# A graph layer, a linear-attention mixer and a gated MLP on one core: the input stage spread out, and three items per mixing turn, two per MLP turn

## The diff under test

The input stage: SP loads only four groups of x at the start; the other three follow the stores of groups 0, 1 and 2, and the weights follow those of groups 3 to 6, three at a time. The counts' store comes ahead of the first stores, their reload and the load of `srcL` come behind them. DVE takes group 0's moments ahead of its work on the edges. The square root's table is loaded by a dummy activation ahead of the first moments, and the square root for the next group moves from behind the third tile of a group to behind the sixth. The tables of the items and the split of the first 768 bias columns are cut into parts that stand between the groups on DVE; the split of the other 1032 columns goes to POOL, one step at the end of a group. The loops: `ITEMS_A` becomes 3 and `ITEMS_B` 2.

```diff
-ITEMS_A, ITEMS_B, ITEMS_2 = 2, 3, 5
+ITEMS_A, ITEMS_B, ITEMS_2 = 3, 2, 5
+X_FIRST = 4
...
-            for g in range(GROUP):
+            def load(g):
...
+            for g in range(X_FIRST):
+                load(g)
...
+                if g == 0:
+                    e.wait_ge(d_ck, 16)
+                    e.dma_start(tv[:], ck_d.partition_broadcast(P)).then_inc(d_ck, 16)
+                    e.wait_ge(v_dst, 1)
+                    e.dma_start(srcx, srcL).then_inc(d_src, 16)
+                if g + X_FIRST < TILES // GROUP:
+                    load(g + X_FIRST)
+                else:
+                    for a, b in loads[3 * (g + X_FIRST - GROUP):3 * (g + X_FIRST - GROUP) + 3]:
+                        e.dma_start(a[:] if not isinstance(a, bass.AP) else a, b).then_inc(d_w, 16)
...
+            e.wait_ge(s_const, 1)
+            e.wait_ge(d_bias, 16 * 6)
+            rest_step(0)
+            rest_step(1)
             for i in range(TILES):
-                u = i % GROUP
+                g, u = divmod(i, GROUP)
                 if u in LOW_POOL:
                     e.wait_ge(a_hi, i + 1)
                     e.tensor_tensor(xhl[:, u, C:2 * C], xb[:, u, :], xhl[:, u, 0:C], ALU.subtract).then_inc(p_low, 1)
+                elif u == GROUP - 1 and g < 6:
+                    rest_step(g + 2)
+            e.sem_inc(s_gb2, 1)
...
+            moments(0)
             e.wait_ge(d_edges, 32)
...
             for g in range(TILES // GROUP):
                 if g + 1 < TILES // GROUP:
                     moments(g + 1)
+                if g == 1:
+                    e.wait_ge(d_bias, 16 * 6)
+                    step(e.tensor_tensor(bias_f[:, C:2 * C], bias_f[:, C:2 * C], b2_f[:], ALU.add))
+                    split_gb(0)
+                if g == 2:
+                    table_start()
+                if 3 <= g < 6:
+                    table_starts(g - 3)
+                if g == 5:
+                    step(e.tensor_scalar(tv[:], tf, -float(P), float((TILES - 1) * P), ALU.mult, ALU.add))
+                    e.sem_inc(s_tab, 1)
                 for i in range(g * GROUP, (g + 1) * GROUP):
                     u = i % GROUP
+                    if g == 1 and u == 4:
+                        split_gb(1)
+                        step(e.tensor_copy(bias[:, 0:3 * C], gbs))
+                        e.sem_inc(s_gb2, 1)
+                    if 2 <= g < 5 and u == 4:
+                        table_steps(g - 2)
...
+            e.activation(sd[:, 0:1], epsb[:, 0:1], ACT.Sqrt, bias=epsb[:, 0:1]).then_inc(a_sd, 1)
...
-                if u == 2 and g + 1 < TILES // GROUP:
+                if u == 5 and g + 1 < TILES // GROUP:
                     spread(g + 1)
```

More of the change, by code:

```diff
@@ L55 @@
 LOW_POOL = (0, 1, 2, 3, 4)
+X_FIRST = 4
+WALKS = ((0, ITEMS_A), (ITEMS_A * TILES, ITEMS_B), (0, ITEMS_2))
 def rows(t):
@@ L717, in _, with moments @@
             step(e.tensor_scalar(vmask[:], itf[:], float(N), None, ALU.is_lt))
+            def moments(g):
+                e.wait_ge(d_x[g], X_IN)
+                for i in range(g * GROUP, (g + 1) * GROUP):
+                    e.bn_stats(st6[:, i, :], res[:, i, :]).then_inc(v_st, 1)
+                for i in range(g * GROUP, (g + 1) * GROUP):
+                    e.wait_ge(v_st, i + 1)
+                    e.bn_aggr(mv[:, i, :], st6[:, i, :]).then_inc(v_var, 1)
+                e.wait_ge(v_var, (g + 1) * GROUP)
+                of = slice(g * GROUP, (g + 1) * GROUP)
+                e.wait_ge(a_sd, g + 2)
+                step(e.reciprocal(rstd[:, of], sd[:, of]))
+                e.scalar_tensor_tensor(shift[:, of], mv[:, of, 0], -1.0, rstd[:, of], ALU.mult, ALU.mult).then_inc(v_scale, 1)
+            moments(0)
             e.wait_ge(d_edges, 32)
@@ L736, in _ @@
             e.sem_inc(s_free, 1)
[L738 to L749, removed]
@@ L751, in _, with table_start, of_item, table_steps @@
-            moments(0)
+            def table_start():
+                e.wait_ge(d_ck, 32)
+                step(e.tensor_tensor(tf, ikf[:], tv[:], ALU.subtract))
+                step(e.memset(lastf, 1.0))
+                step(e.tensor_tensor(lastf[:, 0:ITEMS - 1], tf[0:1, 1:ITEMS], tf[0:1, 0:ITEMS - 1], ALU.subtract))
+            def of_item(a, first, nu):
+                return a[:, first:first + nu * TILES].rearrange("p (b u) -> p b u", u=nu)
+            def table_steps(n):
+                first, nu = WALKS[n]
+                ts, ls = of_item(tf[0:1], first, nu), of_item(lastf, first, nu)
+                step(e.tensor_copy(fw, ts[:, :, 0]))
+                for u in range(nu):
+                    step(e.scalar_tensor_tensor(fw, ls[:, :, u], float(64 << u), fw, ALU.mult, ALU.add))
+                step(e.tensor_copy(words[:, n, :], fw))
@@ new lines, in table_starts @@
+            def table_starts(n):
+                first, nu = WALKS[n]
+                ls = of_item(lastf, first, nu)
+                step(e.tensor_scalar(fw, of_item(tv[0:1], first, nu)[:, :, 0], float(sum(256 << u for u in range(nu))), None, ALU.add))
+                for u in range(nu):
+                    step(e.scalar_tensor_tensor(fw, ls[:, :, u], -float(256 << u), fw, ALU.mult, ALU.add))
+                step(e.tensor_copy(words[:, 3 + n, :], fw))
+            gbs, gbt = bias_f[:, 0:3 * C], S[0:3].rearrange("p a b c -> p (a b c)")[:, 0:3 * C].bitcast(BF16)
@@ L752, in _, with split_gb @@
+            def split_gb(n):
+                step(e.tensor_copy(gbt, gbs))
+                step(e.scalar_tensor_tensor(gbs, gbt, minus[:, n:n + 1], gbs, ALU.mult, ALU.add))
             for g in range(TILES // GROUP):
@@ L763, in _ @@
                                       ).then_inc(v_xnT, 1)
[L765 to L773, removed]
-                step(e.tensor_copy(words[:, n, :], fw))
-                step(e.tensor_scalar(fw, tv[0:1, first:first + nu * TILES].rearrange("p (b u) -> p b u", u=nu)[:, :, 0],
-                                     float(sum(256 << u for u in range(nu))), None, ALU.add))
-                for u in range(nu):
-                    step(e.scalar_tensor_tensor(fw, ls[:, :, u], -float(256 << u), fw, ALU.mult, ALU.add))
-                step(e.tensor_copy(words[:, 3 + n, :], fw))
-            step(e.tensor_scalar(tv[:], tf, -float(P), float((TILES - 1) * P), ALU.mult, ALU.add))
-            e.sem_inc(s_tab, 1)
             def split(line_step, parts, left, t):
@@ L789, in split @@
                     line_step(e.tensor_copy(to, of))
-            e.wait_ge(d_bias, 16 * 6)
-            step(e.tensor_tensor(bias_f[:, C:2 * C], bias_f[:, C:2 * C], b2_f[:], ALU.add))
-            a, b = slice(0, 3 * C), slice(3 * C, BIAS)
-            split(step, [(bias[:, a], bias_f[:, a])], bias_f[:, a], bias_t[:, 0:3 * C])
-            split(step, [(fb1, bias_f[:, 3 * C:3 * C + HID].rearrange("q (p j) -> q j p", j=HJ)),
-                         (fbg, bias_f[:, 3 * C + HID:])], bias_f[:, b], bias_t[:])
-            e.sem_inc(s_gb2, 1)
+            e.wait_ge(s_gb2, 2)
             step(e.memset(xnS, 0.0))
@@ L1382, in _ @@
             e.wait_ge(v_xnT, TILES // 2)
-            e.wait_ge(s_gb2, 1)
+            e.wait_ge(s_gb2, 2)
             def clear(a):
```

23 lines of the change are left out of this document (16 added, 7 removed).

## The program it belongs to

```python
xn = layernorm(x)                                    # 6250 nodes x 256
x = x + gnn(xn, edges) + mix(xn)
x = x + ffn(layernorm(x))                            # 1024 hidden, 8 experts, top one per node

# gnn: two SAGE layers over 100000 edges, sorted by dst
msg = x[src]; agg = segment_sum(msg, dst); cnt = segment_sum(1, dst)
h = relu(agg / max(cnt, 1) @ W1l.T + b1 + x @ W1r.T)  # the second layer: without the relu

# mix: linear attention over all nodes, 8 heads of 32
q, k, v = split(x @ Wqkv.T); q = elu(q) + 1; k = elu(k) + 1
kv = sum over nodes of k outer v; z = 1 / (q . ksum + eps)
x1 = layernorm(q kv z + x) * g1 + b1
out = layernorm(gelu(x1 @ W1.T + b1) @ W2.T + b2 + x1) * g2 + b2
```

## Baseline

| | |
|---|---|
| median of 3 runs | 2484.32 us (2483.02 to 2484.54) |
| profiled execution | 2482.55 us, its span 2480.7 us |
| busy | PE 78%, POOL 68%, DVE 46%, ACT 23% of the span |
| mean granted clock of PE | 0.881 of full speed |
| chain that ended last | PE 41%, POOL 29%, issue 13%, DVE 5%, ACT 4% |

### Profiler output for the unedited kernel

The page is one execution under the profiler, slowest core; times in us unless marked ns, Lnnn a source line. Parts: engine busy times, 40 slices in busy tenths (PEclk is TensorE's granted clock), DMA queues, the critical chain, the costliest instruction groups (busy, mean ns, idle before and its releaser), DMA issues.

```text
span 2480.7 us, 41713 instructions
## 1 busy us (share of the span) xinstructions
PE 1929.8 (78%) x9589; PEld 1190.1 (48%) x9590; DVE 1146.6 (46%) x3193; ACT 560.6 (23%) x1269; POOL 1690.5 (68%) x1751
## 2 busy tenths in 40 slices
PE   3599999888887767666999999786764543679998
PEld 1266666555555444333455555443332211368886
DVE  5544444567766655444655555443332221252221
ACT  5555555422221111110222222111110000101110
POOL 2677767777777777775777777777777777254442
PEclk9999999989998888777999999887776665789999
DMA  5444444444444444443454545454444333235551
GB/s 177 141 125 129 121 121 127 127 132 127 126 126 126 126 124 125 119 119 104 153 175 154 166 157 174 135 160 130 148 129 134 114 117 105 97 136 167 163 166 65
DMA packets 155421, 332.58 MB, mean 134 GB/s; under 512 B 35285, under 2 KB 89527, under 8 KB 155349
## 3 DMA queue, kind: packets, MB, share of 16 engines
q0 software_dynamic: 85824, 248.21, 34.1%
q10 hardware_dynamic: 42630, 58.35, 6.8%
q1 hardware_dynamic: 26898, 25.33, 3.2%
HBM read 273.97 MB, written 58.72 MB: 134 GB/s over the span
## 4 chain that ended last, share of the span: by engine, by line
PE 41%; POOL 29%; issue 13%; DVE 5%; ACT 4%; DMA 3%; POOLq 1%; DVEq 1%; ACTq 1%; SPq 1%
POOL big L657 28%; PE bank L524 15%; PE bank L1633 8%; PE bank L1401 7%; PE bank L1621 2%; PE bank L1407 2%; PE bank L1431 1%; PE bank L1426 1%; PE bank L1556 1%; DMA mbuf<-qT_d 1%; DMA big<-hh_d,edges 1%; PE bank L1474 1%; SPq L552 1%; POOL big L667 1%; POOLq L654 1%
## 5 line engine op out<-in xcount | busy, mean ns | idle before, releaser
L657 POOL DMA_INDIRECT big<-xh_d,edges x782 | 783.4, 1002 | 254.4 <-issue 230.5
L657 POOL DMA_INDIRECT big<-hh_d,edges x782 | 749.8, 959 | 256.0 <-issue 231.7
L1401 PE MATMUL bank<-big,S 128*128 x1960 | 592.2, 429 | 246.8 <-SPq L589 223.4
L804 DVE SCALAR_TENSOR_TENSOR S<-edges,tv,iota 128x512 f16<-128x512 f16 x490 | 365.5, 752 | 454.6 <-PE bank L1401 302.6
L1401 PEld LDWEIGHTS bank<-big,S 128*128 128x128 f16 x1960 | 204.5, 104 | 536.9 <-issue 392.7
L1399 PE MATMUL bank<-ones,S 128*128 128x1 f16 x980 | 166.6, 170 | 114.4 <-SPq L589 109.6
L524 PE MATMUL bank<-turned,x1T 128*128 128x512 f32 x392 | 194.4, 618 | 0.0
L1399 PEld LDWEIGHTS bank<-ones,S 128*128 128x128 f16 x980 | 95.7, 98 | 130.1 <-SPq L589 121.8
L678 POOL DMA_INDIRECT out_dram<-big,node_s x56 | 57.0, 1018 | 147.0 <-DVE big L1137 140.4
L1329 ACT ACTIVATE x1T<-bank 128x256 f32<-128x256 f32 x49 | 18.8, 383 | 528.8 <-PE bank L1407 528.8
L1137 DVE SCALAR_TENSOR_TENSOR big<-bank,prob_s,res 128x256 f32<-128x256 f32 x56 | 27.1, 484 | 180.7 <-PE bank L1635 180.7
(11 more groups left out here) (222 smaller groups left out, 2931.1 us busy)
## 6 DMA issues: line engine op xcount, KB each, us to landing
hx_d<-mbuf ACTq DMA_DIRECT2D x49, 512.0 KB
big<-xh_d,edges POOLq DMA_INDIRECT x782
big<-hh_d,edges POOLq DMA_INDIRECT x782
big<-in_fwd_dram SPq DMA_DIRECT2D x8, 1024.0 KB, 6.0
xh_d<-big SPq DMA_DIRECT2D x49, 128.0 KB, 1.8
qT_d<-abuf ACTq DMA_DIRECT2D x49, 128.0 KB
hh_d<-HL ACTq DMA_DIRECT2D x49, 128.0 KB
mbuf<-qT_d ACTq DMA_DIRECT2D x49, 128.0 KB
```

The lines of the kernel that those rows point to most:

```text
L657: e.indirect_dma_start(G[:, r, n % SC, :], None, table, bass.IndirectOffsetOnAxis(ap=srcx[:, n:n + 1], axis=0)).then_inc(d_g[r], 16)
L804: VI.done(e.scalar_tensor_tensor(S[:, walk.u, :, :], dst[:, bass.ds(c * SC, SC)].unsqueeze(2).to_broadcast([P, SC, P]), tv[:, bass.ds(k, 1 ...
L1401: ins = e.matmul(AGG[:], S[:, walk.u, j, :], G[:, bass.ds(slot, 1), j, :].rearrange("p a c -> p (a c)"), start=False, stop=False, skip_gro ...
```

## Measured

Change in run time: -0.55%.

| | kernel before | changed kernel |
|---|---|---|
| median of 5 runs, us | 2483.0 (2480.5 to 2484.5) | **2468.3** (2466.7 to 2471.8) |
| ratio to before, 95% interval | 1 | **0.9945** [0.9931, 0.9960] |
| span of the profiled execution, us | 2480.7 | 2464.9 |
| first gather | 88.42 | 95.11 |
| first gather of layer 2 | 1138.71 | 1124.27 |

The changed kernel is 0.55% faster: 14.7 us, where 7.2 were forecast. The time is inside the range and on the forecast side, but the gain is twice the forecast, and the way there isn't the forecast one. Between the first gathers of layer 2 the two traces are 14.4 us apart, and only 1.4 us come behind that point. The 14.4 are three terms: the gathers start 6.7 us **later**, they take 21.3 us less from the first to the end of the last (1032.2 before, 1010.9 now), and from there to layer 2 it is 0.2 us more.

A forecast was written before the change was run, and what follows sets the result against it. POOL's gathers were taken to bound layer 1, with PE tighter in the mixing loop. Gains of 2.3, 2.7, 8.5 and 2.0 us make 15.5, less 8.3 given back: 2484.3 - 7.2 = 2477 us, range 2461 to 2495.

The forecast's parts named there:

- Input stage: Before the gathers: 16.0 us gap goes, 13.6 us of delays come; first gather at 86.1, a gain of 2.3 us.
- unpriced loss: Input stage: DVE's two-input steps and POOL's long bias steps may hold each other up; bound a loss of 4 us.
- Bias steps off the gathers: First gathers: four slowed beside DVE's bias steps return to normal length, a gain of 2.7 us.
- Mixing loop: Three items a turn: POOL sets the pace, 8.5 us of waits on PE go, the gathers take 554 us.
- The 375 us in the bound for PE: Mixing loop: base of PE's upper bound, 375 + 49 x 2.5 + 11 x 4.4 = 546 us.
- MLP loop: Two items a turn: DVE's turn 8.75 us, an end 3.3 us, first to last sum 450 us.
- End of the layer: Layer 1's end: last item starts some 2 us behind the last sum, layer 2 begins at 1131.5, 7.2 us earlier.
- 8.3 are given back because DVE, no longer POOL, ends the layer: Layer 1's end: of 15.5 us gained in the parts, 8.3 are lost because DVE ends the layer.
- all that any rebalancing of the loops can free on POOL: Both loops: POOL's true waits, 10.5 us, are the most that rebalancing can free.
- Slower rival: MLP loop: PE cools while waiting for queries, turns of 9.25 us, loop 24 us longer, 2501 us; chance 0.2.
- describes just this: MLP loop: the skill's rule that a loop with compute shorter than its DMA wait loses the clock each turn.
- Faster rival: Input stage keeps its gain, gathers start at 79 and stay the bound; layer ends 22.6 us earlier, 2462 us; chance 0.2.

The follow-up runs named there:

- e3_rest_dve: The changed kernel with POOL's bias steps taken off it and put back on DVE behind the tables: 2467.0 us.
- e12_half_stats: The changed kernel with both sets of statistics in an MLP-loop turn taken over the first 128 of 256 columns only: 2470.4 us, ratio 0.9944.
- e2_input: The changed kernel with two items in the mixing loop and three in the MLP loop, as before: 2477.9 us, ratio 0.9979.

## Review

### Why the prediction was right, step by step

The time fell into the range because errors of opposite sign, 12 and 20 us, met; that is luck in part, and the gain was 14.7 us where 7.2 were forecast. The forecast put layer 2 at 1131.5, it came at 1124.3: the first gather 9.0 later than forecast, the mixing loop 3.3 longer, the MLP loop 13 shorter, its end 6.5 shorter.

- **Input stage: wrong** (a gain of 2.3 forecast, a loss of 6.7 measured; outside 82 to 90). Two terms failed. "DVE now begins its moments where the edge work began, at 7.72": they begin at 11.24, since the first group of x isn't there before, so the first tile gained 2.4 and not 5.9. And the delays, forecast as 13.6 us, were 19.5 (83.17 - 15.04 less six groups of 8.1). Their places were right: ACT waits for transposes at the end of the second, fourth and sixth group. Their size lacked POOL's hold on DVE, which the text had named as an unpriced loss: three shifts of 1.08 to 1.21 us, 3.8 us at the first gather by e3_rest_dve. The other 2 us have no experiment of their own. The rule of the Trainium skill ("SBUF — State Buffer", section "SBUF: two separate sides"), that a DVE operation with two SBUF inputs and a GpSimd operation that reads SBUF exclude each other for the whole instruction, whichever is first, fits to 0.03 us in all three: the first of these shifts ends at 45.75, POOL's step at 45.72.
- **Bias steps off the gathers: right**, a little smaller. The four gathers of 1.32 to 2.11 us before, the last of them in the earlier trace rows, were the seventh to the tenth; over 0.946 each they cost 2.7 us together, and 0.2 now. The first 98 gathers together lost 5.2 us and before 7.1: 1.9 in place of 2.7.
- **Mixing loop: right.** The 375 us in the bound for PE stand in no row, but PE wasn't the bound: no waits of POOL on PE; 430 gathers take 557.3 us (554 forecast), and the first sum comes 20.0 us behind the last of them (20).
- **MLP loop: right in kind, 13 us too long.** The turn is 8.6 (8.75 forecast; of its bounds 8.57 and 8.78, the upper one should be 9.50 - 0.75 = 8.75 by the earlier trace rows): 48 x 0.15 = 7. The nine ends cost 3.0 in the mean, not 3.3; the first two turns are short, 6.8 and 7.6. From the first sum to the last it is 437 us.
- **End of the layer: wrong.** "The last item starts some 2 us behind the last sum": it starts 2.7 ahead. With the 3 us set aside for a slow PE, which weren't needed, 21.4 us became 14.9.
- **"8.3 are given back because DVE, no longer POOL, ends the layer": not given back.** DVE does end it in the change's trace, but within some us of the moment when the gathers allow it anyway, as e12_half_stats shows. The gathers' stretch is 21.3 us shorter: 10.8 are waits that went, where 10.5 were forecast, and 10.5 are faster gathers, where 2.7 were forecast. So the waits weren't "all that any rebalancing of the loops can free on POOL".
- **Slower rival: didn't come.** PE waits for the queries 1.4 us in the mean (67.3 us in 47 turns), and the granted clock of the loop is 0.90 where it was 0.86, but the turn is DVE's. The prediction's "describes just this" was a misreading: a wait of 1.4 us in 8.6 is shorter than PE's work in the turn (358.25 us in some 49 turns, 7.3 each). **Faster rival:** its second half, gathers still the bound, came within some us; its first half failed (first gather 95.11, not 79).

How much of the 10.5 us of faster gathers is the change's stays open: the 782 gathers take 772 to 782 us in the kernels with the new split, and 783.4 and 779.4 in the two with the old one. Most of their delay lies beside DVE's one-hots. Laying the records over each other, 226 gathers of the kernel before overlap a one-hot, and 141 of these are longer than 1 us; of the 556 others 34 are. The 141 cost 35.9 us over 0.946 each; in the change 132 cost 27.7. Such a pair from the change:

```profile
865.66 1.55 DVE L856 SCALAR_TENSOR_TENSOR S<-edges,tv,iota 128x512 f16<-128x512 f16 x2 [0.27 <-issue]
...
866.12 1.10 POOL L686 DMA_INDIRECT big<-xh_d,edges  x1 [0.30 <-issue]
```

But in the other kernels with the new split the same sum goes from 26.7 to 34.6 us, and in e2_input, with the old split, it is 34.7. That the new split causes fewer such meetings isn't shown.

### What to carry to other kernels

Before adding up the parts of a change, ask whether two of them pay for the same wait: here an early PE and a new split each removed POOL's waits, and together they removed them once, while the price of the first stayed. Small parts put into the gaps of a stage delay it if the engine that takes them sits between two others in every round: here those on DVE and POOL made 9.4 us (95.11 against 85.66), and behind the stage, where a ring hid them, they cost nothing that could be measured. And when two engines end a stage level, test it by leaving out work on one of them; work that is added can vanish in the steps beside it and tell nothing.

### What the runs showed of the hardware that was not expected

- POOL's steps hold DVE as DVE's hold POOL: an instruction of 0.17 us took 1.12, until POOL's 1.90 us step ended, even though POOL's touched 3 partitions. Of the three steps that did it, two had two inputs and one, a cast, had one.
- A useless write of 0.27 us on DVE in every turn left the median turn at 8.63 us (8.62 without), although DVE's chain sets that turn: half of the columns left out of two statistics, 0.13 us shorter each, made it 0.25 shorter.
- The load of 106 rows (the partial tile) landed 6.6 us after its issue where the 48 full loads took 3.1 in the median. Issued earlier, it held up the last updates of the loads behind it, and the group was there at 10.6, within the spread of 10.6 to 11.2 of the other kernels.
